# Message-passing block with a long convolution: the second pair's hand-written order, and three small steps put on GpSimd

## The chip, the cores and the metric

The kernel runs on one core of one Trainium2 chip. The metric is the device time of one execution in microseconds (us). Engines are named as in the profile: PE is TensorE, PEld its weight loads, DVE VectorE, ACT ScalarE, POOL GpSimd, and SP the queue that issues most transfers.

## The reference, cut to what matters

Sixty-four graphs of 128 nodes with 128 features each are worked on independently.

```python
h = jnp.maximum(_layernorm(x, axis=-1), 0.0)
h1 = relu(_bn(_conv1d(hT, conv1_w, 0), ...))
x_conv = relu(_bn(_conv1d(h1, conv2_w, 8), ...) + hT)        # 17 taps along the nodes
s = h @ w_se.T + b_se                                        # 3 numbers a node
sq = jnp.sum(s * s, axis=-1)
dist = sq[:, :, None] + sq[:, None, :] - 2.0 * jnp.einsum('bnd,bmd->bnm', s, s)
msg = relu(h @ w_msg.T + b_msg)
x_nmp = jnp.einsum('bnm,bmd->bnd', jnp.exp(-dist) * adj, msg)
gi, gh = concatenate([x_conv, x_nmp]) @ w_ih.T + b_ih, h @ w_hh.T + b_hh
r, z = sigmoid(gi_r + gh_r), sigmoid(gi_z + gh_z)
n = tanh(gi_n + r * gh_n)
x = x + (1.0 - z) * n + z * h
```

## The kernel before, in words

**Tiles and stages.** The 64 graphs go in eight "pairs" of eight graphs, each made of two groups of four (`GB = 4`, `PB = 8`, `NP = 8`). The code counts pairs from 0, so `s = 0` is the first pair and `s = 1` the second. A float32 product is made of three: each operand is split into a rounded high part (fp32r, written by ACT) and a low part that is the rest (a DVE subtraction of two SBUF operands); PE adds high by high, high by low and low by high (lines 1212 to 1217 and 1344 to 1351). The 17-tap convolution is done on four phases of the nodes with combined taps, as nine groups of products named g, g0, g1, a, a0, a1, b, b0, b1 (line 64), in that order.

**One pair's work.** DVE takes statistics of x (`x_stats`, `x_moments`), POOL raises the variance to the power -0.5 and makes the bias (`norm_rstd`, lines 398 to 407), ACT writes the normalised x (`x_normed`), PE transposes it (`h_transposes`), and the messages, the first convolution, the distances, the edges and the aggregation follow. The distance of two nodes is one bf16 product whose sides hold the three numbers and their squared sum, each split into three bf16 parts: `dist_sides` (lines 832 to 864) is 14 small DVE instructions that write them, `dist_transposes` (PE, line 1302) turns them, `dist_sides_out` (ACT, line 530) copies them out of PSUM, `distances` (PE, line 1314) multiplies. The convolution's sums are closed by `common_part`, `parity_part`, `conv_out` and `conv_low`. The gates of a pair are four units of two graphs: `gate_seed` (ACT, the biases into PSUM), `gru_hidden` and `gru_conv` (PE), `gates_rz` (ACT), `n_gate_in` (DVE), `gate_n` (ACT), then the state update `z_times_h`, `add_x`, `z_times_n`, `result` (DVE) on half a pair. `h_nodes` (ACT) writes the state by node that `z_times_h` reads.

**What sets the order.** Every engine's instructions stand in an order written out by hand, and each engine works strictly through its own list, waiting on semaphores. `first_pair` is such a list for pair 0 with the weights' preparation in it (transposes of the taps, differences of taps, the split of every weight group by `weights_high` on ACT and `weights_low` on DVE); it also starts pair 1. `iteration(s)` is the list for pair s together with the next pair's first stages (t = s + 1), with special cases for s = 1 (DVE lines 1126 to 1188, ACT lines 677 to 716). For s = 1 DVE runs `phase_sums` of pair 2 only after the state update of pair 0's second half (lines 1173 to 1176), and `x_stats` and `x_moments` of pair 3 after the first gates (lines 1183 to 1186). `gates_rz(1, 0)` on ACT stands behind `a1_high_sums(2)`, which reads those phase sums (lines 707 to 710).

**Queues around the change.** POOL in the kernel before does the constants, three small transfers, the powers and one addition of biases; between the powers it waits. In `first_pair` ACT's list runs `dist_sides_out(0)`, `weights_high("a0")`, `("a1")`, `("b")`, `x_normed(1, 0)`, `x_normed(1, 1)`, `weights_high("b0")` (lines 622 to 628); DVE's runs `messages(0)`, `norm_columns(1)`, the low parts of g0 and g1, `odd_differences(0)`, `dist_sides(0)`, the low part of a, `second_differences(0)`, `a1_low_phases(0)`, `common_part(0)`, the low part of a0, `x_stats(1)`, `x_moments(2, ...)`, the low part of a1 (lines 1062 to 1076). PE's list has `dist_transposes(0)` between the groups g1 and a (line 1446) and `dist_transposes(1)` between the third and the fourth graph's gates of pair 0 (line 1468).

## Time and profile before

| | us |
|---|---|
| median of 3 runs (318.15 to 318.52) | 318.49 |
| the profiled execution | 318.41 |
| its span in the profile | 316.4 |
| PE busy | 290.6 (92%) |
| DVE busy | 268.6 (85%) |
| ACT busy | 228.4 (72%) |
| POOL busy | 28.5 (9%) |
| mean granted TensorE clock | 0.981 |

The span is what the profile's rows cover; the execution's own time is 2.0 us more, outside the rows. Busy shares are means over stages that have different limits, so the rows further down are read by stage. In a row of a timeline the columns are start and duration in us, engine, line, operation and tiles, how often it runs back to back, and in brackets how long its engine stood idle before and what released it. In a row of busy times by stretch stand its start and end, its length, the busy time and number of instructions of PE, PEld, DVE, ACT and POOL, then the granted TensorE clock (1.00 is 2.4 GHz, 0.50 is 1.2 GHz), the DMA engines' share and GB/s. A duration of a short DVE or ACT instruction overlaps the next one's start by about 0.1 us.

### The profile page before, as it was taken

The page shows a single profiled execution, that of the slowest core. Times are in us where ns is not written, and L with a number is a line of the kernel's source. Part 1 is how long each engine was busy: PE and PEld are TensorE (multiplying, and loading weights), DVE is VectorE, ACT ScalarE, POOL GpSimd, SP SyncE. Part 2 cuts the span into 40 slices and gives each one's busy share as a digit, 9 for nine tenths or more (in the row PEclk, how much of TensorE's full clock was granted, in tenths as well). Part 3 has the DMA queues.
Part 4 walks back from the last instruction along what each step waited for, and adds up shares of the span by engine and source line. Part 5 has one row for each costly group of instructions (what it writes and reads, how often), then busy time and mean ns, then how long its engine had stood idle before and what let it go on. Part 6 is the DMA issues. An engine that isn't in the chain of part 4 may idle for free.

```text
span 316.4 us, 6221 instructions
## 1 busy us (share of the span) xinstructions
PE 290.6 (92%) x2110; PEld 280.9 (89%) x2110; DVE 268.6 (85%) x657; ACT 228.4 (72%) x438; POOL 28.5 (9%) x34
## 2 busy tenths in 40 slices
PE   7978679989993799999999999999999999999991
PEld 6777569979993799999999999999999999999990
DVE  6799999997786689997999799979998898876465
ACT  1766699897827586789787997799678967758241
POOL 4400400200000300040002000300013000000000
PEclk9999999999997789999999999999999999999998
DMA  6991069192194100483019310852057210001002
GB/s 208 233 211 39 1 157 225 30 219 39 33 211 124 36 2 0 105 181 114 3 41 218 108 36 0 201 141 61 0 136 162 71 33 2 0 28 42 2 0 66
DMA packets 28834, 27.86 MB, mean 88 GB/s; under 512 B 2538, under 2 KB 20468, under 8 KB 28676
## 3 DMA queue, kind: packets, MB, share of 16 engines
q1 hardware_dynamic: 27848, 27.01, 36.4%
q10 hardware_dynamic: 860, 0.40, 0.4%
q0 software_dynamic: 96, 0.07, 0.4%
q8 instruction: 17, 0.28, 0.4%
q14 instruction: 13, 0.11, 0.1%
HBM read 23.27 MB, written 4.19 MB: 87 GB/s over the span
## 4 chain that ended last, share of the span: by engine, by line
PE 63%; issue 19%; DVE 7%; ACT 6%; POOL 4%; ACTq 0%; POOLq 0%; DVEq 0%
PE banks L1213 10%; PE banks L1214 10%; PE banks L1215 10%; PE banks L1347 8%; PE banks L1348 8%; PE banks L1349 8%; PE banks L1340 4%; PE banks L1297 3%; POOL rstd L402 2%; PE banks L1268 1%; ACT x_norm L466 1%; PE banks L1320 1%; DVE h_lo L795 1%; DVE place L931 1%; DVE place L966 1%
## 5 line engine op out<-in xcount | busy, mean ns | idle before, releaser
L1213 PE MATMUL banks<-a_hi,w_hi 128*128 128x248 f32 (+2 forms) x328 | 93.5, 285 | 6.3 <-DVE w_lo L984 3.6
L1214 PE MATMUL banks<-a_lo,w_hi 128*128 128x248 f32 (+2 forms) x328 | 91.1, 278 | 0.0
L1215 PE MATMUL banks<-a_hi,w_lo 128*128 128x248 f32 (+2 forms) x328 | 91.1, 278 | 0.0
L1213 PEld LDWEIGHTS banks<-a_hi,w_hi 128*128 128x128 f32 x328 | 61.8, 189 | 8.8 <-issue 5.5
L1214 PEld LDWEIGHTS banks<-a_lo,w_hi 128*128 128x128 f32 x328 | 61.9, 189 | 0.5
L1215 PEld LDWEIGHTS banks<-a_hi,w_lo 128*128 128x128 f32 x328 | 61.8, 188 | 0.0
L586 ACT ACTIVATE banks<-gate_bias 128x512 f32<-128x512 f32 x64 | 35.2, 597 | 2.9 <-DVE place L937 2.9
L402 POOL TENSOR_TENSOR rstd<-var_eps,halves 128x8 f32<-128x8 f32 (+1 forms) x9 | 18.2, 2025 | 206.8 <-DVE var_eps L777 206.8
L561 ACT ACTIVATE conv_hi<-place 128x512 fp32r<-128x512 f32 x16 | 16.8, 1140 | 17.8 <-DVE place L918 17.8
L1347 PE MATMUL banks<-w_hi,h_hi 128*128 128x384 f32 x64 | 23.1, 361 | 6.9 <-ACT banks L586 6.9
L591 ACT ACTIVATE place<-banks 128x512 f32<-128x512 f32 (+1 forms) x33 | 19.1, 580 | 14.2 <-PE banks L1349 11.9
L1348 PE MATMUL banks<-w_lo,conv_hi 128*128 128x384 f32 x64 | 22.3, 349 | 0.0
L1348 PE MATMUL banks<-w_lo,nmp_hi 128*128 128x384 f32 x64 | 22.3, 348 | 0.0
L1347 PE MATMUL banks<-w_hi,conv_hi 128*128 128x384 f32 x64 | 22.2, 347 | 0.0
L1349 PE MATMUL banks<-w_hi,nmp_lo 128*128 128x384 f32 x64 | 22.2, 347 | 0.0
L1347 PE MATMUL banks<-w_hi,nmp_hi 128*128 128x384 f32 x64 | 22.2, 346 | 0.0
L1349 PE MATMUL banks<-w_hi,conv_lo 128*128 128x384 f32 x64 | 22.1, 346 | 0.0
L1348 PE MATMUL banks<-w_lo,h_hi 128*128 128x384 f32 x64 | 22.1, 346 | 0.0
L1349 PE MATMUL banks<-w_hi,h_lo 128*128 128x384 f32 x64 | 22.1, 346 | 0.0
L931 DVE SCALAR_TENSOR_TENSOR place<-place,banks 128x256 f32<-128x256 f32 (+1 forms) x33 | 13.5, 409 | 9.7 <-ACT place L591 9.4
L918 DVE SCALAR_TENSOR_TENSOR place<-banks,bn_scale,place 128x256 f32<-128x256 f32 x32 | 13.9, 477 | 8.3 <-PE banks L1215 7.7
L880 DVE TENSOR_TENSOR nmp_lo<-banks,nmp_hi 128x512 fp32r<-128x512 f32 x16 | 11.0, 688 | 10.5 <-ACT nmp_hi L548 10.4
(155 smaller groups left out, 708.2 us busy)
## 6 DMA issues: line engine op xcount, KB each, us to landing
adj_in<-in_adj SPq DMA_DIRECT2D x64, 256.0 KB, 6.1
place<-in_x SPq DMA_DIRECT2D x32, 64.0 KB, 2.4
out<-x_slot SPq DMA_DIRECT2D x32, 64.0 KB
out<-place SPq DMA_DIRECT2D x30, 64.0 KB
x_slot<-in_x SPq DMA_DIRECT2D x28, 64.0 KB, 2.4
place<-in_L_gnn_conv_w SPq DMA_DIRECT2D x1, 1088.0 KB, 6.7
place<-in_L_gnn_w_ih SPq DMA_DIRECT2D x1, 384.0 KB, 6.8
x_slot<-in_x ACTq DMA_DIRECT2D x4, 64.0 KB, 2.4
```

What stands on the lines that cost most here:

```text
L402: pool.tensor_tensor(rstd[t % 3][:, graphs], var_eps[:, graphs], halves[:, graphs], ALU.pow).then_inc(rstd_ready, 1)
L561: act.activation(by_node(conv_hi[:, half(k)]), conv_f[:, half(k)].rearrange("p (n b) -> p n b", b=GB), ACT.Relu).then_inc(convhi_ready, 1)
L586: act.activation(bank[gate_bank(s, b)][:, :], gate_bias[:, :], ACT.Copy).then_inc(seed_ready, 1)
L591: act.activation(t_rz[:, slots(s, u), :], gate_cols(s, u, RZ_COL, HN_COL), ACT.Tanh, scale=0.5).then_inc(rz_ready, 1)
L918: dve.scalar_tensor_tensor(to, product, bn_scale[:, 1:2], rest, ALU.mult, ALU.add).then_inc(convf_ready, 1)
L931: dve.scalar_tensor_tensor(unit_buf(s, u), t_rz[:, slots(s, u), 0:D], 1.0, gate_cols(s, u, HN_COL, GC), ALU.add, ALU.mult).then_inc(hn_rea ...
L1213: pe.matmul(out, w_hi[:, mat, :], hi, start=start, stop=False)
L1214: pe.matmul(out, w_hi[:, mat, :], lo, start=False, stop=False)
L1215: final = pe.matmul(out, w_lo[:, mat, :], hi, start=False, stop=stop)
L1347: pe.matmul(out, high, w_high, start=False, stop=False, skip_group_check=True)
L1348: pe.matmul(out, high, w_low, start=False, stop=False, skip_group_check=True)
L1349: final = pe.matmul(out, low, w_high, start=False, stop=stop, skip_group_check=True)
```

## The change

It puts three things on POOL and orders the second pair's work anew:

- `dist_sides` of pairs 0 and 1, as 21 instructions instead of DVE's 14 (a broadcast copy is split up, and the sum over three numbers is two additions); `dist_sides` of pairs 2 to 7 stays on DVE. PE's `dist_transposes(0)` and `(1)` wait for POOL's count.
- `x_moments` from pair 1 on, as eight instructions instead of seven, each time just ahead of `norm_rstd`. `x_stats` of pair s waits, from s = 2, until the moments of the pair before are made, since they share tiles.
- `norm_columns` of the second normalisation: three instructions on columns of one element.
- POOL's list becomes: `norm_columns`, `dist_sides(0)`, `x_moments(1)`, `norm_rstd` of pair 1, the addition of biases, `dist_sides(1)`, then moments and power of every later pair.
- PE: `dist_transposes(1)` moves behind the fourth graph's gates of pair 0. ACT: `gates_rz(0, 1)` moves ahead of `dist_sides_out(1)`.
- DVE gets a list `second_pair` in place of `iteration(1)`; ACT's `iteration(1)` is reordered, and half of pair 1's `h_nodes` moves into `iteration(2)`.

```diff
@@ -417,11 +420,86 @@
                                    ).then_inc(bn_rstd_ready, 1)
                 pool.wait_ge(bn_rstd_ready, 2 * i + 1)
                 pool.tensor_tensor(bn_rstd[:, col], bn_rstd[:, col], halves[:, col], ALU.pow).then_inc(bn_rstd_ready, 1)
+            def norm_columns():
+
+                col = slice(1, 2)
+                pool.wait_ge(bn_rstd_ready, 4)
+                pool.wait_ge(bn_chain, 3)
+                pool.tensor_tensor(bn_scale[:, col], vcol[:, 4:5], bn_rstd[:, col], ALU.mult).then_inc(bn_chain, 1)
+                pool.wait_ge(bn_chain, 4)
+                pool.tensor_tensor(bn_ms[:, col], vcol[:, 6:7], bn_scale[:, col], ALU.mult).then_inc(bn_chain, 1)
...
+            def dist_sides(t):
+                e = ms_b[:, :, D:D + NSE]
+                pool.wait_ge(dve_const, DVE_CONSTS)
+                pool.wait_ge(msb_ready, 3 * (t + 1))
+                wait(pool, distT_done, t)
+                pool.tensor_tensor(s_sq[:, :, :], e, e, ALU.mult).then_inc(ssq_ready, 1)
+                pool.tensor_copy(emb[:, :, 0:NSE], e).then_inc(emb_ready, 1)
+                pool.wait_ge(ssq_ready, t + 1)
+                pool.tensor_tensor(s_sq[:, :, 0], s_sq[:, :, 0], s_sq[:, :, 1], ALU.add).then_inc(two_ready, 1)
+                pool.wait_ge(two_ready, t + 1)
+                pool.tensor_tensor(emb[:, :, NSE], s_sq[:, :, 0], s_sq[:, :, 2], ALU.add).then_inc(emb_ready, 1)
+                pool.wait_ge(emb_ready, 2 * (t + 1))
+                pool.tensor_copy(emb_part[:, :, 0, :], emb[:, :, :]).then_inc(part_ready, 1)
+                pool.wait_ge(part_ready, 3 * t + 1)
+                pool.tensor_tensor(emb_rest[:, :, :], emb[:, :, :], emb_part[:, :, 0, :], ALU.subtract
+                                   ).then_inc(rest_ready, 1)
+                for k in range(3):
+                    pool.tensor_copy(dist_l[:, :, k * EMB:(k + 1) * EMB], emb_part[:, :, 0, :]).then_inc(first_in_ready, 1)
+                pool.wait_ge(rest_ready, t + 1)
+                pool.tensor_copy(emb_part[:, :, 1, :], emb_rest[:, :, :]).then_inc(part_ready, 1)
+                pool.wait_ge(part_ready, 3 * t + 2)
+                pool.tensor_tensor(emb_part[:, :, 2, :], emb_rest[:, :, :], emb_part[:, :, 1, :], ALU.subtract
+                                   ).then_inc(part_ready, 1)
+                for k in range(3, 5):
+                    pool.tensor_copy(dist_l[:, :, k * EMB:(k + 1) * EMB], emb_part[:, :, 1, :]).then_inc(first_in_ready, 1)
+                right = dist_r[:, :, 0:6 * EMB].rearrange("n b (k e) -> n b k e", k=6)
+                for k, part in ((3, 0), (4, 1), (5, 0)):
+                    pool.tensor_scalar(right[:, :, k, 0:NSE], emb_part[:, :, part, 0:NSE], 2.0, None, ALU.mult
+                                       ).then_inc(first_in_ready, 1)
+                pool.wait_ge(part_ready, 3 * (t + 1))
+                pool.tensor_copy(dist_l[:, :, 5 * EMB:6 * EMB], emb_part[:, :, 2, :]).then_inc(first_in_ready, 1)
+                for part in range(3):
+                    pool.tensor_scalar(right[:, :, part, 0:NSE], emb_part[:, :, part, 0:NSE], 2.0, None, ALU.mult
+                                       ).then_inc(first_in_ready, 1)
+                pool.tensor_scalar(dist_r[:, :, ONE_SLOT:ONE_SLOT + 3], emb_part[:, :, :, NSE], -1.0, None, ALU.mult
+                                   ).then_inc(first_in_ready, 1)
+
+            def x_moments(t):
+
+                i = t + 1
+                pool.wait_ge(stats_ready, PB * i)
+                if t == 1:
+                    pool.wait_ge(xnorm_ready, PB)
+                    pool.wait_ge(vareps_ready, 2)
+                else:
+                    pool.wait_ge(xnorm_ready, PB * t)
+                even, odd = stats[:, :, 1], stats[:, :, 4]
+                pool.tensor_tensor(halves_sum[:, :], even, odd, ALU.add).then_inc(parts_ready, 1)
+                pool.tensor_tensor(halves_diff[:, :], even, odd, ALU.subtract).then_inc(parts_ready, 1)
+                pool.tensor_tensor(sq_sum[:, :], stats[:, :, 2], stats[:, :, 5], ALU.add).then_inc(parts_ready, 1)
+                pool.wait_ge(parts_ready, 3 * (i + 1))
+                pool.tensor_tensor(diff_sq[:, :], halves_diff[:, :], halves_diff[:, :], ALU.mult).then_inc(parts2_ready, 1)
+                pool.tensor_scalar(sq_mean[:, :], sq_sum[:, :], 1.0 / D, EPS, ALU.mult, ALU.add).then_inc(parts2_ready, 1)
+                pool.tensor_scalar(neg_mean[:, :], halves_sum[:, :], -0.5, None, ALU.mult).then_inc(mean_ready, 1)
+                pool.wait_ge(parts2_ready, 2 * (i + 1))
+                pool.tensor_scalar(diff_sq[:, :], diff_sq[:, :], 0.25, None, ALU.mult).then_inc(quarter_ready, 1)
+                pool.wait_ge(quarter_ready, t)
+                pool.tensor_tensor(var_eps[:, :], diff_sq[:, :], sq_mean[:, :], ALU.add).then_inc(vareps_ready, 1)
+
+            norm_columns()
+            dist_sides(0)
+            x_moments(1)
             norm_rstd(2, 1, slice(0, PB))
             pool.wait_ge(gate_bias_in, 16 * 4)
             pool.tensor_tensor(gate_bias[:, RZ_COL:HN_COL], gate_bias[:, RZ_COL:HN_COL], hidden_bias[:, :], ALU.add
                                ).then_inc(gate_bias_ready, 1)
+            dist_sides(1)
             for t in range(2, NP):
+                x_moments(t)
                 norm_rstd(t + 1, t, slice(0, PB))
 
         @block.scalar
@@ -651,8 +729,8 @@
                 conv1_out(1, 1)
                 gate_seed(0, 4)
                 gate_seed(0, 5)
+                gates_rz(0, 1)
                 dist_sides_out(1)
-                gates_rz(0, 1)
                 gate_seed(0, 6)
                 gate_seed(0, 7)
                 gate_n(0, 0)
@@ -683,6 +761,8 @@
                 if s > 1 and ahead:
                     h_flat(t, 0)
                     h_flat(t, 1)
+                if s == 2:
+                    h_nodes(s - 1, 1)
                 g_scaled(s)
                 if s > 1:
                     h_nodes(s, 0)
...
                 if s == 1:
+                    x_normed(s + 2, 0)
+                    x_normed(s + 2, 1)
+                    conv_high(s, 0)
+                    conv_high(s, 1)
+                    a1_high_sums(t)
+                    gates_rz(s, 0)
+                    gates_rz(s, 1)
+                    gate_seed(s, GB)
+                    gate_seed(s, GB + 1)
+                    nmp_high(t, 0)
+                    gate_seed(s, GB + 2)
+                    gate_seed(s, GB + 3)
+                    nmp_high(t, 1)
+                    gate_n(s, 0)
                     h_nodes(s, 0)
+                    a1_high_phases(t)
                 else:
                     h_nodes(s, 1)
-                conv_high(s, 0)
-                conv_high(s, 1)
...
 
             def x_stats(s, k):
                 dve.wait_ge(x_in[s % 4][k], x_count(s))
+                if s > 1:
+                    dve.wait_ge(vareps_ready, s + 1)
...
@@ -1060,11 +1154,9 @@
                 a1_low_sums(0)
                 dve.wait_ge(bias_in, 32)
                 messages(0)
-                norm_columns(1)
                 weights_low("g0")
                 weights_low("g1")
                 odd_differences(0)
-                dist_sides(0)
                 weights_low("a")
                 second_differences(0)
                 a1_low_phases(0)
@@ -1072,7 +1164,6 @@
                 weights_low("a0")
                 x_stats(1, 0)
                 x_stats(1, 1)
-                x_moments(2, 2 * PB, slice(0, PB))
                 weights_low("a1")
                 odd_differences(1)
                 residual(0, 0)
@@ -1101,13 +1192,11 @@
                 conv_low(0, 0)
                 messages(1)
                 conv_low(0, 1)
-                dist_sides(1)
                 n_gate_in(0, 0)
                 phase_sums(1)
                 x_stats(2, 0)
                 x_stats(2, 1)
                 n_gate_in(0, 1)
-                x_moments(3, 3 * PB, slice(0, PB))
                 adj_transposed(1, 0)
                 adj_transposed(1, 1)
                 z_times_h(0, 0)
@@ -1120,44 +1209,72 @@
                 n_gate_in(0, 2)
                 nmp_low(1, 1)
 
+            def second_pair():
+                h_low(2, 0)
+                h_low(2, 1)
+                n_gate_in(0, 3)
+                a1_low_phases(1)
+                messages(2)
+                x_stats(3, 0)
+                x_stats(3, 1)
+                common_part(1)
+                dist_sides(2)
+                residual(1, 0)
+                residual(1, 1)
+                parity_part(1, 0)
+                z_times_h(0, 1)
+                conv_out(1, 0, 0)
+                conv_out(1, 0, 1)
+                z_times_n(0, 1)
+                phase_sums(2)
+                adj_transposed(2, 0)
+                parity_part(1, 1)
+                conv_out(1, 1, 0)
+                conv_out(1, 1, 1)
+                adj_transposed(2, 1)
+                add_x(0, 0)
+                conv_low(1, 0)
+                conv_low(1, 1)
+                masked_edges(2, 0)
+                masked_edges(2, 1)
+                result(0, 0)
+                n_gate_in(1, 0)
+                n_gate_in(1, 1)
+                a1_low_sums(2)
+                nmp_low(2, 0)
+                nmp_low(2, 1)
+                z_times_h(1, 0)
+                z_times_n(1, 0)
+                a1_low_phases(2)
+                add_x(0, 1)
+                result(0, 1)
+                n_gate_in(1, 2)
+                add_x(1, 0)
+                result(1, 0)
...
@@ -1195,7 +1300,8 @@
                 n_gate_in(s, 2)
 
             first_pair()
-            for s in range(1, NP):
+            second_pair()
+            for s in range(2, NP):
                 iteration(s)
             last = NP - 1
             z_side(last, 1)
@@ -1300,7 +1406,10 @@
                     m.then_inc(msg_done, 1)
 
             def dist_transposes(t):
-                pe.wait_ge(dist_in_ready, DIST_OPS * (t + 1))
+                if t < 2:
+                    pe.wait_ge(first_in_ready, FIRST_DIST_OPS * (t + 1))
+                else:
+                    pe.wait_ge(dist_in_ready, DIST_OPS * (t - 1))
                 pe.wait_ge(a1f_ready, 2 * t + 2)
                 if t == 0:
                     pe.wait_ge(taps_ready, 2)
@@ -1465,9 +1574,9 @@
                 conv1(1, 1)
                 gru_hidden(0, (2,))
                 gru_conv(0, (2,))
-                dist_transposes(1)
                 gru_hidden(0, (3,))
                 gru_conv(0, (3,))
+                dist_transposes(1)
                 gru_unit(0, 2)
                 distances(1, 0)
                 distances(1, 1)
```

## Rows read from the trace of the kernel before

**Rows 1.** Busy time by stretch; columns as told under the profile before.

```profile
46.62:66.80 20.18, 19.81 (x136) 19.09 (x136) 19.30 (x56) 17.42 (x33) 1.86 (x2) 1.00 0.71 151
66.80:113.17 46.37, 38.87 (x257) 37.27 (x256) 35.72 (x85) 30.96 (x60) 3.09 (x2) 0.89 0.44 95
113.17:147.07 33.90, 33.89 (x257) 33.26 (x255) 30.16 (x73) 27.70 (x53) 3.57 (x2) 1.00 0.37 85
```

**Rows 2.** Timeline of PE, 92 to 124 us.

```profile
93.43 1.95 PE L1340 MATMUL banks<-edge_m,ms_b 128*128 128x128 f32 x16
100.40 0.69 PE L1347 MATMUL banks<-w_hi,h_hi 128*128 128x384 f32 x1 [5.02 <-ACT banks L586]
...
108.38 0.44 PE L1347 MATMUL banks<-w_hi,h_hi 128*128 128x384 f32 x1 [1.91 <-ACT banks L586]
```

**Rows 3.** Busy time by stretch, 100.40 to 106.50 us.

```profile
100.40:106.50 6.10, 6.07 (x18) 5.62 (x18) 6.00 (x20) 2.34 (x6) 3.09 (x2) 0.52 0.41 114
```

**Rows 4.** Timeline of ACT, second and third pair.

```profile
82.40 2.16 ACT L586 ACTIVATE banks<-gate_bias 128x512 f32<-128x512 f32 x4
...
96.07 1.30 ACT L517 ACTIVATE a_hi<-a_f 128x1320 fp32r<-128x1320 f32 x1 [5.58 <-DVE a_f L810]
...
117.70 1.69 ACT L477 ACTIVATE place<-place,norm_bias,rstd 128x128 f32<-128x128 f32 x4
```

**Rows 5.** Timeline of DVE, second and third pair.

```profile
98.84 0.42 DVE L931 SCALAR_TENSOR_TENSOR place<-place,banks 128x256 f32<-128x256 f32 x1 [2.86 <-ACT place L591]
...
104.27 1.22 DVE L820 TENSOR_TENSOR a_lo<-a_f,a_hi 128x1024 fp32r<-128x1024 f32 x1
...
116.57 0.69 DVE L949 SCALAR_TENSOR_TENSOR place<-place 128x512 f32<-128x512 f32 x1
...
122.34 0.74 DVE L891 SCALAR_TENSOR_TENSOR place<-banks,bn_scale,place 128x512 f32<-128x512 f32 x1
```

**Rows 6.** Timeline of DVE, first pair.

```profile
19.50 1.38 DVE L827 TENSOR_TENSOR ms_b<-banks,bias_row 128x396 f32<-128x396 f32 x3
...
23.73 0.18 DVE L836 TENSOR_TENSOR s_sq<-ms_b 128x24 f32<-128x24 f32 x1
...
25.43 0.69 DVE L984 TENSOR_TENSOR w_lo<-place,w_hi 128x512 fp32r<-128x512 f32 x1
...
29.16 0.81 DVE L984 TENSOR_TENSOR w_lo<-place,w_hi 128x640 fp32r<-128x640 f32 x1
29.89 1.64 DVE L760 BATCH_NORM_STATS2 stats<-x_slot 128x6 f32<-128x128 f32 x8
...
32.31 0.82 DVE L984 TENSOR_TENSOR w_lo<-place,w_hi 128x640 fp32r<-128x640 f32 x1
33.04 1.22 DVE L992 TENSOR_TENSOR place<-place 128x1024 f32<-128x1024 f32 x1
```

**Rows 7.** Timeline of ACT, first pair.

```profile
26.02 1.57 ACT L535 ACTIVATE dist_lT<-banks 32x256 bf16<-32x256 bf16 x4
...
27.90 1.36 ACT L451 ACTIVATE w_hi<-place 128x640 fp32r<-128x640 f32 x2
...
35.19 3.19 ACT L466 ACTIVATE x_norm<-x_slot,norm_bias,rstd 128x128 f32<-128x128 f32 x8 [0.26 <-POOL norm_bias L406]
38.28 0.72 ACT L451 ACTIVATE w_hi<-place 128x640 fp32r<-128x640 f32 x1
```

**Rows 8.** Timeline of POOL.

```profile
0.86 0.10 POOL L390 MEMSET halves<- 128x8 f32 x1
...
6.44 0.20 POOL L406 TENSOR_TENSOR norm_bias<-neg_mean,rstd 128x4 f32<-128x4 f32 x1
...
32.47 2.16 POOL L402 TENSOR_TENSOR rstd<-var_eps,halves 128x8 f32<-128x8 f32 x1 [17.88 <-DVE var_eps L777]
...
61.06 1.66 POOL L402 TENSOR_TENSOR rstd<-var_eps,halves 128x8 f32<-128x8 f32 x1 [25.22 <-DVE var_eps L777]
...
102.99 2.86 POOL L402 TENSOR_TENSOR rstd<-var_eps,halves 128x8 f32<-128x8 f32 x1 [39.99 <-DVE var_eps L777]
```

105 lines of the change are left out of this document (41 added, 64 removed).

## The prediction

> **What bounds the kernel now.** I read the busy times by stretch first. From the third pair on a pair takes 33.9 us of which PE is busy 33.89; the second pair takes 46.4 us and keeps PE busy for 38.9 of them, part of it at a lower clock; the stretch ahead of it, from the first aggregation on, has PE busy for 19.8 of 20.2 us [rows 1]. So in pairs three to eight nothing that DVE, ACT or POOL does less of is worth anything. 12.5 us lie in the second pair, and time can be won or lost in the first pair, before 46.6 us.
>
> Next the timeline of PE in the second pair. PE runs through to the aggregation, then stands still for 5.02 us, again for 1.91 us, and what follows the first stop runs at a granted clock of 0.52 on the mean, mostly at 1.2 GHz: those 6.1 us do what 3.2 do at 2.4 GHz, a loss of 2.9 [rows 2, 3]. Both stops are released by ACT's gate seeds. ACT had waited 5.58 us for DVE's phase sums of the next pair, with the gates' tanh queued behind, and DVE's gate arithmetic then waited 2.86 us for that tanh [rows 4, 5].
>
> Last the first pair on DVE, ACT and POOL [rows 6 to 8]. There ACT's normalisation of pair two starts 0.26 us after POOL is ready for it, at 35.19, and the high parts of b0 go straight after it, at 38.28 [rows 7]. That is a tight chain over three engines.
>
> **The second pair's order.** DVE now makes the phase sums in the gap before the group b1 is done, and ACT's a1_high_sums no longer waits. The tanh of the first unit starts as soon as PE has closed it, which it does before the aggregation. From there ACT's tanh (0.6), two DVE instructions (about 0.85) and ACT's seed (0.6) make 2.1 us; a second tanh lies beside them on ACT. The aggregation, 1.95 us, hides this within 0.3 us [rows 2, 4, 5]. Both stops and the slow clock behind them go, and the second pair falls from 46.4 to about 34.1 us: **-12.3**.
>
> **What is late next.** The new lists push work into the third pair. After the seeds ACT runs two more seeds, two casts, a tanh, then pair two's first h_nodes (about 1.65): some 5.5 us, which end 1.9 us before PE is done with pair two (the aggregation's end at 95.4, two units of gates of 3.2 us each, 101.9, against 100.0). Only then can DVE go on: z_times_h, z_times_n, a1_low_phases (1.22), add_x, result, a pair of gate instructions, add_x, result, and the last pair of gate instructions, six of about 0.65 each, two pairs of 0.85 and 1.2, some 6.7 with what overlaps: 106.7 [rows 5]. ACT's tanh, two copies of h and the moved h_nodes follow, 3.2 us [rows 4]: 109.9. In the kernel before, z_times_h at this place started 3.4 us after PE began the third pair (116.57 against 113.17), and common_part ended 6.5 us later, just when PE's group a0 wanted it [rows 1, 5]. Now it starts 8.0 us after (109.9 against 101.9). What PE has to hide it is no more than before, so group a0 waits for about 4.5 us: **+4.5**. This number hardly depends on PE, since DVE's and ACT's lists set it.
>
> Some 4 us of it come in one piece. The trace shows a stop of 5.02 us followed by the lower clock [rows 2, 3]. A stop of 4 us has no row; its price lies between 0 and the 2.9 of that row. It is nearer to 5.02 than to none, so I take the whole: **+2.9**.
>
> **POOL in the first pair.** An unhindered POOL instruction on a few columns takes 0.10 to 0.20 us, and a dependent one comes, by my estimate, some 0.3 after the one before [rows 8]. On that, the 21 instructions of dist_sides take about 4.7 us from 20.9, the end of the message sums; DVE starts them at 23.73 now and ends at 25.5 [rows 6]. But POOL is not unhindered. The power of 128x8 takes 1.66 us at 61.06, beside transposes on DVE, and 2.16 and 2.86 at 32.47 and 102.99, where DVE had just begun an instruction with two SBUF inputs. 32.47 plus 2.16 is 1.6 after the start of DVE's next one at 33.04, and 102.99 plus 2.86 is 1.6 after the next one at 104.27 [rows 5, 6, 8]. So POOL waits until DVE's instruction of this kind ends, and one POOL instruction gets in at each such end.
>
> The Trainium skill, SBUF — State Buffer, section "Who interferes with whom", states this as a lock that whichever of the two begins first holds for its whole instruction, so that the other blocks. The waiting of POOL agrees with it; that DVE would wait for a POOL instruction in the same way is the third rival.
>
> Between 20.9 and 27.4 DVE runs seven such instructions (low parts of g0, g1 and a, three differences, a1_low_phases) with one gap of 0.9 us, in which it waits for ACT's high part of a: some 12 POOL instructions get through. From 27.4 DVE waits itself, and the last nine run freely in 1.1 to 1.8 us. I put the end at 28.8 (28.5 to 29.5), against 25.5. PE's transposes, ACT's five copies (26.02 to 28.0) and its high part of a0 (0.65) come after, so DVE's low part of a0 starts 3.1 us after POOL's end, at 31.9 where it was 29.16: +2.7. The 1.70 us of dist_sides and 0.46 of norm_columns that DVE no longer does are lost in that wait [rows 6, 7].
>
> Then the statistics of pair two end 2.7 us later, at 34.25 instead of 31.53. From there to ACT's start of the normalisation the kernel before takes 3.66 us (0.78 of moments on DVE, the power, the bias) [rows 6, 7]. The new one has eight instructions on POOL in four dependent steps, then the power and the bias, among the low part of a1, a difference of 1.22 us, a residual and the low part of b, all with two SBUF inputs. Unhindered that is 3.6 us; with one per DVE instruction I count 5.9 to 6.1. The normalisation starts at about 40.2 instead of 35.19, and the high and low parts of b0 behind it are late by the same 5.0. DVE has nothing to do in between, as its list waits there. The rest of the first pair is bound by DVE and then by PE, which has 0.4 us of waits to give; the new place of dist_transposes(1), four short transposes, costs about that much again since POOL's sides of pair two end at some 63. **+5.0** (-0.6 unhindered, +6.5 with POOL at its slowest).
>
> **Without effect.** The moments of later pairs go from DVE to POOL (0.78 us a pair) under a busy PE, and POOL has 30 us for them. x_stats' new wait is met, as the moments ahead are a pair old. SP's stores of pair one come up to 10 us later, with the next load of x behind them; that tile is read in the third pair, some 10 us after.
>
> **Sum.** The profiled execution is 318.41 (span 316.4), 0.08 below the median. 318.41 + 5.0 - 12.3 + 4.5 + 2.9 = 318.5. I forecast **318.4**, no change; 0.2% (0.64 us) is about what a measurement here can tell from none, so "the same" is 317.85 to 319.13.
>
> **Rivals.**
> 1. POOL is not held up, and its instructions pass between DVE's. For it: the waits shown are of one instruction each, never of a queue of short ones. Against it: both of POOL's long powers fit the end of a DVE instruction to 0.1 us. The first pair would then gain 0.6 instead of losing 5.0: 312.8.
> 2. The clock stays at 2.4 GHz through the wait before a0. For it: the wait is shorter than the only one that shows a fall. 315.5.
> 3. Slower: DVE waits for POOL too. Place: the two-input instructions of DVE in the first pair, from 20.9 to 40. Price: about 0.2 us for each of some 11 POOL instructions that get in between, 2.2 us: 320.6. Against it: DVE's instruction at 33.04 began 0.73 after the one at 32.31, as such instructions do, with a power on POOL between them [rows 6, 8]. It decides from 0.07 us an instruction on, which puts the forecast past 319.13.
>
> **Chances.** Forecast 0.45 (316.8 to 320), first rival 0.25, second 0.13, third 0.12, others 0.05. Faster: 0.16 of the forecast's own, the two first rivals, 0.54; the same 0.16; slower 0.30. The range from 311.5 to 321.0 takes in the first and third rival with a us beyond.
>
> **What would show it.** Right: no stop of PE near the second aggregation, 34 us for the second pair; a wait of some 4 us before a0 of the third; POOL's sides of pair one ending after 28; x_norm on ACT starting near 40; DVE idle before the low parts of a0 and b0. Wrong: POOL's 21 instructions within 5 us, x_norm at 35, or a new stop in the gates of pair two.

## The result, and the profile after

The changed kernel takes 322.25 us (median of 4 runs, 321.95 to 322.74) against 318.32 for the kernel before: ratio 1.0132, 95% interval 1.0105 to 1.0160. It is slower by 1.3%, and the forecast of 318.4 with its range to 321.0 missed it. The profiled execution has 322.74 us, with a span of 320.8.

Where the time went is read from PE. Its transposes of a pair's x open the last two stretches of [rows 1]: those of the third pair open PE's second pair, and so on.

| | before | after | forecast | measured |
|---|---|---|---|---|
| second pair begins, us | 66.80 | 75.67 | +5.0 | **+8.9** |
| second pair, us | 46.37 | 34.08 | -12.3 | **-12.3** |
| third pair, us | 33.90 | 41.28 | +4.5 and +2.9 | **+7.4** |

That makes +4.0, and 0.4 more towards the end makes the 4.4 us by which the spans differ. Busy time by stretch of the changed kernel; the first three rows answer to those of [rows 1], the last three show the wait in the third pair and what follows it:

```profile
54.66:75.67 21.01, 19.75 (x136) 19.16 (x137) 18.45 (x39) 17.76 (x34) 8.95 (x31) 1.00 0.84 168
75.67:109.75 34.08, 34.04 (x257) 33.25 (x256) 29.96 (x68) 29.10 (x56) 3.56 (x10) 1.00 0.43 90
109.75:151.03 41.28, 36.71 (x257) 35.78 (x256) 33.34 (x72) 29.32 (x58) 3.43 (x10) 0.92 0.38 89
151.03:184.91 33.88, 33.87 (x256) 33.28 (x255) 30.02 (x67) 27.67 (x53) 3.46 (x10) 1.00 0.41 94
...
121.02:124.93 3.91, 0.00 (x0) 0.03 (x1) 3.74 (x19) 1.72 (x2) 0.00 (x0) 0.80 0.00 0
124.93:128.35 3.42, 3.42 (x17) 3.33 (x18) 3.42 (x8) 1.25 (x4) 0.00 (x0) 0.50 0.01 2
128.35:131.80 3.45, 3.45 (x30) 3.42 (x29) 1.62 (x9) 1.50 (x4) 1.43 (x8) 0.73 0.00 0
```

The second pair now has PE busy for 34.04 of 34.08 us. The timeline of PE shows the same: no stop behind the aggregation at 101.46, where [rows 2] had 5.02 and 1.91, but one of 5.32 in the first pair, one ahead of the transposes of x, one of 1.25 for the second pair's sides, and one of 3.91 in the third pair.

```profile
30.24 0.29 PE L1419 MATMUL banks<-ident_b,dist_l 128*128 128x128 bf16 x1 [5.32 <-POOL dist_r L468]
...
44.93 1.12 PE L1374 MATMUL banks<-ident,x_norm 128*128 128x128 f32 x4 [3.15 <-ACT x_norm L544]
...
66.75 0.23 PE L1419 MATMUL banks<-ident_b,dist_l 128*128 128x128 bf16 x1 [1.25 <-POOL dist_r L468]
...
101.46 1.95 PE L1449 MATMUL banks<-edge_m,ms_b 128*128 128x128 f32 x16
...
124.93 0.55 PE L1319 MATMUL banks<-a_hi,w_hi 128*128 128x256 f32 x1 [3.91 <-DVE place L985]
```

The stop of 5.32 leads to POOL. Its timeline in the first pair, from the first of the sides' instructions to the second pair's norm_bias (in the kernel before DVE began the sides at 23.73 [rows 6] and was done with them at 25.5):

```profile
21.03 2.41 POOL L439 TENSOR_TENSOR s_sq<-ms_b 128x24 f32<-128x24 f32 x1 [5.47 <-DVE ms_b L921]
...
24.39 0.66 POOL L448 TENSOR_TENSOR emb_rest<-emb,emb_part 128x32 f32<-128x32 f32 x1
25.00 1.43 POOL L451 COPY dist_l<-emb_part 128x32 bf16<-128x32 bf16 x3
26.38 1.20 POOL L453 CAST emb_part<-emb_rest 128x32 bf16<-128x32 f32 x1
27.66 0.25 POOL L455 TENSOR_TENSOR emb_part<-emb_rest,emb_part 128x32 bf16<-128x32 f32 x1
...
28.17 0.82 POOL L461 TENSOR_SCALAR dist_r<-emb_part 128x24 bf16<-128x24 bf16 x3
...
29.90 0.28 POOL L468 TENSOR_SCALAR dist_r<-emb_part 128x24 bf16<-128x24 bf16 x1
35.99 1.84 POOL L481 TENSOR_TENSOR halves_sum<-stats 128x8 f32<-128x8 f32 x1 [5.80 <-DVE stats L854]
...
40.79 2.12 POOL L405 TENSOR_TENSOR rstd<-var_eps,halves 128x8 f32<-128x8 f32 x1
42.99 0.20 POOL L409 TENSOR_TENSOR norm_bias<-neg_mean,rstd 128x8 f32<-128x8 f32 x1
```

DVE's timeline beside it. s_sq ends 0.09 us after the last of three instructions with two SBUF inputs, at 23.35; halves_sum ends 0.06 after the second of two, at 37.77. The last row is z_times_h in the third pair:

```profile
20.80 1.42 DVE L1078 TENSOR_TENSOR w_lo<-place,w_hi 128x512 fp32r<-128x512 f32 x2
22.13 1.22 DVE L1086 TENSOR_TENSOR place<-place 128x1024 f32<-128x1024 f32 x1
24.25 0.69 DVE L1078 TENSOR_TENSOR w_lo<-place,w_hi 128x512 fp32r<-128x512 f32 x1 [0.90 <-ACT w_hi L529]
...
33.52 0.82 DVE L1078 TENSOR_TENSOR w_lo<-place,w_hi 128x640 fp32r<-128x640 f32 x1 [5.35 <-ACT w_hi L529]
34.27 1.64 DVE L854 BATCH_NORM_STATS2 stats<-x_slot 128x6 f32<-128x128 f32 x8
35.82 0.81 DVE L1078 TENSOR_TENSOR w_lo<-place,w_hi 128x640 fp32r<-128x640 f32 x1
36.55 1.22 DVE L1086 TENSOR_TENSOR place<-place 128x1024 f32<-128x1024 f32 x1
...
118.26 0.69 DVE L1043 SCALAR_TENSOR_TENSOR place<-place 128x512 f32<-128x512 f32 x1 [2.06 <-ACT place L555]
```

ACT stands in the first pair where [rows 7] showed it running: the copies of the sides 4.9 us later, x_norm 8.0 us later and the high part of b0 behind it by as much:

```profile
30.89 1.57 ACT L613 ACTIVATE dist_lT<-banks 32x256 bf16<-32x256 bf16 x4 [5.27 <-PE banks L1419]
...
32.76 1.35 ACT L529 ACTIVATE w_hi<-place 128x640 fp32r<-128x640 f32 x2
...
43.23 3.18 ACT L544 ACTIVATE x_norm<-x_slot,norm_bias,rstd 128x128 f32<-128x128 f32 x8 [4.80 <-POOL norm_bias L409]
46.32 0.72 ACT L529 ACTIVATE w_hi<-place 128x640 fp32r<-128x640 f32 x1
```

### The profile page after: what moved, and what is told of

Same layout as the page of the kernel before. It is cut to its first block, busy times and chain, and to the rows that moved or that the text cites. A ratio compares the mean times of both kernels' runs of the same rounds, so it can differ in the third digit from the quotient of the medians.

```text
span 320.8 us, 6255 instructions
## 1 busy us (share of the span) xinstructions
PE 292.7 (91%) x2110; PEld 283.8 (88%) x2110; DVE 260.6 (81%) x577; ACT 228.3 (71%) x438; POOL 50.7 (16%) x135
## 4 chain that ended last, share of the span: by engine, by line
PE 66%; DVE 8%; issue 7%; ACT 3%; POOL 2%; DVEq 0%; ACTq 0%
PE banks L1319 11%; PE banks L1320 11%; PE banks L1321 11%; PE banks L1456 8%; PE banks L1457 8%; PE banks L1458 8%; PE banks L1449 3%; PE banks L1403 3%; PE banks L1374 1%; PE banks L1429 1%; DVE place L1050 1%; ACT place L555 1%; DVE place L1060 1%; DVE place L1025 1%; DVE place L1043 1%
## 5 line engine op out<-in xcount | busy, mean ns | idle before, releaser
L1319 PE MATMUL banks<-a_hi,w_hi 128*128 128x248 f32 (+2 forms) x328 | 96.0, 293 | 7.0 <-DVE place L985 3.9
L1321 PE MATMUL banks<-a_hi,w_lo 128*128 128x248 f32 (+2 forms) x328 | 93.3, 284 | 0.0
L1320 PE MATMUL banks<-a_lo,w_hi 128*128 128x248 f32 (+2 forms) x328 | 93.3, 284 | 0.0
L1319 PEld LDWEIGHTS banks<-a_hi,w_hi 128*128 128x128 f32 x328 | 64.2, 196 | 8.9 <-issue 6.7
L1320 PEld LDWEIGHTS banks<-a_lo,w_hi 128*128 128x128 f32 x328 | 64.3, 196 | 0.5
L1321 PEld LDWEIGHTS banks<-a_hi,w_lo 128*128 128x128 f32 x328 | 64.1, 195 | 0.0
L481 POOL TENSOR_TENSOR halves_sum<-stats 128x8 f32<-128x8 f32 x7 | 3.1, 442 | 153.4 <-DVE stats L854 153.4
L613 ACT ACTIVATE dist_lT<-banks 32x256 bf16<-32x256 bf16 x32 | 12.0, 374 | 18.0 <-PE banks L1419 17.4
L1456 PE MATMUL banks<-w_hi,h_hi 128*128 128x384 f32 x64 | 22.4, 349 | 0.0
L1019 DVE SCALAR_TENSOR_TENSOR conv_lo<-place,conv_hi 128x512 fp32r<-128x512 f32 x16 | 17.0, 1107 | 4.9 <-ACT conv_hi L639 4.9
```

The lines of the kernel that those rows point to most:

```text
L613: act.activation(dist_lT[rows, :, q, :], bank[B_F0][rows, 0:N].bitcast(BF16).rearrange("p (k n) -> p k n", k=2), ACT.Copy).then_inc(dlT_re ...
L1019: dve.scalar_tensor_tensor(low, flat, 0.0, high.bitcast(F32), ALU.max, ALU.subtract).then_inc(convlo_ready, 1)
L1319: pe.matmul(out, w_hi[:, mat, :], hi, start=start, stop=False)
L1320: pe.matmul(out, w_hi[:, mat, :], lo, start=False, stop=False)
L1321: final = pe.matmul(out, w_lo[:, mat, :], hi, start=False, stop=stop)
L1456: pe.matmul(out, high, w_high, start=False, stop=False, skip_group_check=True)
```

## The experiments

The theory to be tried: the first pair's 8.9 us come from POOL's two lists (the sides, the moments), each slow beside DVE's instructions with two SBUF inputs, with ACT's and PE's lists queued behind; the third pair's 7.4 us come from one wait and the clock after it. All kernels below are the changed one with the edit shown, if nothing else is said. PE's stretches, those of the profiled execution (in run 1 it is 1.2 us below the median):

| kernel | second pair begins | second pair | third pair | median us | ratio to before, 95% interval |
|---|---|---|---|---|---|
| before | 66.80 | 46.37 | 33.90 | 318.3 | |
| after | 75.67 | 34.08 | 41.28 | 322.25 | 1.0105 to 1.0160 |
| 1 sides on DVE | 70.92 | 34.11 | 40.42 | 317.94 | 0.9971 to 1.0012 |
| 2 moments on DVE | 72.10 | 34.12 | 41.12 | 319.07 | 1.0014 to 1.0046 |
| 3 both on DVE | 67.32 | 34.11 | 41.26 | 314.24 | 0.9866 to 0.9918 |
| 4 POOL's work alone | 78.76 | 48.42 | 33.88 | 332.87 | 1.0448 to 1.0519 |
| 5 queues | 70.62 | 34.12 | 40.43 | 317.06 | 0.9954 to 0.9992 |
| 6 third pair | 75.82 | 34.11 | 36.70 | 318.31 | 0.9994 to 1.0025 |
| 7 both mended | 67.31 | 34.11 | 36.71 | 309.47 | 0.9711 to 0.9757 |
| 8 third pair again | 67.41 | 34.12 | 35.96 | 308.80 | 0.9686 to 0.9714 |
| 9 sums late | 67.40 | 35.68 | 36.72 | 311.12 | 0.9757 to 0.9790 |

### 1 to 3. POOL's two lists, each and both given back to DVE

```diff
             norm_columns()
-            dist_sides(0)
-            x_moments(1)
             norm_rstd(2, 1, slice(0, PB))
...
                 odd_differences(0)
+                dist_sides(0)
                 weights_low("a")
...
                 x_stats(1, 1)
+                x_moments(2, 2 * PB, slice(0, PB))
                 weights_low("a1")
```

The first run undoes the sides alone, the second the moments, the third both, each with the counts that PE and POOL wait for.

> The changed kernel (322.25 us) with one part undone: the sides of the first pair's distances are made on VectorE again, everything else stays, so GpSimd still makes the moments of x of the second pair. Theory (GpSimd's two lists are each slow beside VectorE's two-input instructions, and ScalarE's list stands behind each): the first list is worth the 5.3 us by which PE's first distance transposes came late, and about as much of it goes as the second list does not hide behind; GpSimd would begin its moments when the statistics end, at about 31.6, and wait through two VectorE instructions to about 33.9, and x_norm of the second pair would start at about 39.4 instead of 43.2 (35.2 before). So 322.25 - 3.8 = about 318.4, and PE's h_transposes of the third pair at about 71.8 instead of 75.67. Rival (the moments alone set the loss, the sides being hidden): no change, 322. Rival (the sides alone set it): -8.9, 313.4.

> The changed kernel with the other part undone: the moments of x of the second pair are made on VectorE again, the sides of the first distances stay on GpSimd. Theory: the statistics still end at 35.9, 4.0 us later than before since VectorE waits for ScalarE's w_hi behind the sides; seven VectorE instructions of 0.75 us follow, the power on GpSimd as before, and x_norm of the second pair starts at about 35.19 + 4.1 = 39.3. So about 8.9 - 4.1 = 4.8 us less than the changed kernel, near 317.5. Rival (the sides alone set the loss): no change, 322. Rival (the moments alone set it): 313.4.

> The changed kernel with both of GpSimd's lists of the first pair undone; the sides of the second pair's distances, the later moments and the new order of the second pair stay. Theory: the whole 8.9 us of the first pair comes back, PE's h_transposes of the third pair start at 66.8 +- 0.5, the second pair stays at 34.1 and the third at 41.3: 313.4 us (312.5 to 314.5). Rival (the sides of the second pair's distances or the three column operations on GpSimd hold a part of it): 315 to 318, with the start of the third pair's transposes at 68 to 71.

ACT's start of x_norm in the first, the second and the third of these runs (timelines of ACT):

```profile
38.48 3.19 ACT L543 ACTIVATE x_norm<-x_slot,norm_bias,rstd 128x128 f32<-128x128 f32 x8 [4.81 <-POOL norm_bias L409]
```

```profile
39.67 3.19 ACT L543 ACTIVATE x_norm<-x_slot,norm_bias,rstd 128x128 f32<-128x128 f32 x8 [0.26 <-POOL norm_bias L409]
```

```profile
34.70 3.19 ACT L542 ACTIVATE x_norm<-x_slot,norm_bias,rstd 128x128 f32<-128x128 f32 x8 [0.26 <-POOL norm_bias L409]
```

Against the run with both undone, the sides on POOL cost 319.07 - 314.24 = 4.8 us and the moments 317.94 - 314.24 = 3.7; together they cost 322.25 - 314.24 = 8.0. The starts of the second pair say the same with less spread: 72.10 - 67.32 = 4.78, 70.92 - 67.32 = 3.60 and, together, 75.67 - 67.32 = 8.35. So the two lists' costs add up, neither hides behind the other, and both rivals that put the loss on one list fall. (The first expectation took PE's idle time of 5.3 us for the delay of its distance transposes; they came 30.24 - 25.59 = 4.65 later than before.) The second run is 1.6 us above its expectation, which took off 4.8 us where its own start of x_norm, 39.3 for 43.2, gives 3.9; x_norm came at 39.67. The third run is 0.8 us above its expectation, within the range given there. It reaches the first aggregation 0.5 us earlier than the kernel before (46.13 against 46.62) and begins the second pair 0.5 us later; in between PE waits 1.43 us for the second pair's sides, which are still POOL's. So these sides hold 0.8 to 1.0 us of the 8.9, where the forecast had counted 0.4.

### 4. POOL's work alone, in the kernel before

This is the change without its order of the second pair: DVE's and ACT's `iteration(1)`, PE's place of `dist_transposes(1)` and ACT's of `gates_rz(0, 1)` are those of before.

```diff
-            def second_pair():
...
-            second_pair()
-            for s in range(2, NP):
+            for s in range(1, NP):
                 iteration(s)
...
+                dist_transposes(1)
                 gru_hidden(0, (3,))
                 gru_conv(0, (3,))
-                dist_transposes(1)
```

> The kernel before with nothing but GpSimd's work moved there (the sides of the first two pairs' distances, the moments from the second pair on, the columns of the second normalisation); the second pair keeps its old order on every engine. Theory: the first pair loses its 8.9 us; the second pair keeps its three stops on PE (46.4 us) and the third its 33.9, so 318.4 + 8.9 = about 327 us (325.5 to 328); VectorE's list of the second pair is shorter by the moments (0.75 us), which could give back up to 1 us. Rival (the loss in the first pair is half made up by the freed VectorE in the second pair): 322 to 324.

It is 5.9 us slower than expected, in both pairs: the second pair begins 3.1 us later than in the changed kernel and takes 2.0 us longer than in the kernel before. PE's timeline, first its wait for the second pair's sides ahead of the fourth graph's gates in the first pair, then the two stops of the second pair, the second of which was 1.91 us in [rows 2]:

```profile
66.72 0.23 PE L1384 MATMUL banks<-ident_b,dist_l 128*128 128x128 bf16 x1 [2.84 <-POOL dist_r L468]
...
111.34 0.69 PE L1421 MATMUL banks<-w_hi,h_hi 128*128 128x384 f32 x1 [5.02 <-ACT banks L664]
122.62 0.69 PE L1421 MATMUL banks<-w_hi,h_hi 128*128 128x384 f32 x1 [6.10 <-ACT banks L664]
```

POOL's sides of the second pair are ready when they were in the changed kernel (66.72 against 66.75). PE has one graph's gates less to do ahead of them here, so it waits longer, and the granted clock of the 3.4 us behind the wait is 0.61.

The first of POOL's moments of the fourth pair, which waits through three instructions of DVE (112.91 to 116.16), and ACT's x_norm between two pairs of gate seeds:

```profile
113.07 3.16 POOL L481 TENSOR_TENSOR halves_sum<-stats 128x8 f32<-128x8 f32 x1 [42.51 <-DVE stats L839]
```

```profile
120.44 1.65 ACT L544 ACTIVATE x_norm<-place,norm_bias,rstd 128x128 f32<-128x128 f32 x4 [7.07 <-POOL norm_bias L409]
121.99 1.10 ACT L664 ACTIVATE banks<-gate_bias 128x512 f32<-128x512 f32 x2
```

So the moments were not without effect on POOL: in the old order they came beside a run of DVE's instructions, and the gate seeds that PE waits for stood behind x_norm. The change's parts belong together: its new order has the statistics early in the pair and PE's distance transposes later. There the eight instructions of the fourth pair's moments take 0.20 to 0.28 us each (84.12 to 86.14), and PE's wait for the second pair's sides is 1.25 us.

### 5. POOL's work kept, nothing queued behind it that does not need it

```diff
@@ ACT, first_pair
-                dist_sides_out(0)
                 weights_high("a0")
                 weights_high("a1")
+                dist_sides_out(0)
                 weights_high("b")
+                weights_high("b0")
                 x_normed(1, 0)
                 x_normed(1, 1)
-                weights_high("b0")
@@ PE, first_pair
-                dist_transposes(0)
                 conv2_product(0, "a")
-                distances(0, 0)
-                distances(0, 1)
                 gru_transposes(0)
                 gru_transposes(1)
                 conv2_product(0, "a0")
+                dist_transposes(0)
                 conv2_product(0, "a1")
+                distances(0, 0)
+                distances(0, 1)
                 conv2_product(0, "b")
```

> The changed kernel with GpSimd's work as it is, but nothing queued behind it that does not need it: in the first pair ScalarE makes the high parts of a0 and a1 ahead of the copies of the distances' sides, and that of b0 ahead of x_norm of the second pair; PE does the transposes of the distances behind product a0 and the distances behind a1. Theory (it is the place in the lists, not the length of GpSimd's work): low part of a0 on VectorE at about 28, statistics end at about 31, moments on GpSimd from about 31 to 36.5, power and bias to 39, x_norm at about 39.2 instead of 43.2, and b0 no longer behind it: 322.25 - 4 to -6, about 317. Rival (GpSimd's two lists set the time wherever they stand, since x_norm needs both): 321 to 322.5.

As expected, 317.06, with x_norm at 38.78. The second pair begins 5.05 us earlier than in the changed kernel: so much of the 8.9 us is the place in the lists, not the length of POOL's work. Of the rest, x_norm needs both lists: POOL's sides end at 32.48 there, since the last of them took 1.98 us beside two instructions of DVE, and only then come the moments.

### 6 to 8. The third pair, and all of it together

```diff
@@ ACT, iteration
+                if s == 2:
+                    h_nodes(s - 1, 1)
                 gate_n(s - 1, 1)
...
-                if s == 2:
-                    h_nodes(s - 1, 1)
@@ DVE, iteration
-                z_side(s - 1, 1)
-                n_side(s - 1, 1)
+                if s > 2:
+                    z_side(s - 1, 1)
+                    n_side(s - 1, 1)
                 if ahead:
                     messages(t)
                     dist_sides(t)
                 common_part(s)
+                if s == 2:
+                    z_side(s - 1, 1)
+                    n_side(s - 1, 1)
```

> The changed kernel with the order of its third iteration changed alone: ScalarE makes h_nodes of the second side of the pair before (h_nodes(1,1)) ahead of gate_n(1,1) instead of behind h_flat of the next pair, and VectorE makes messages, the sides of the distances and the common part ahead of z_side(1,1) and n_side(1,1). Theory (the third pair's 41.3 us are the wait of 3.9 us ahead of product a0, which stands behind those four VectorE instructions, and a clock that the wait lowers): no wait over 0.5 us there, granted clock 0.95 or more all through the pair, the pair at 33.9 to 34.3 and the kernel at 322.25 - 7.2 = about 315. Rival (the clock falls in the third pair whatever the wait, as a late consequence of the stops of the first pair): the wait goes, the low clock stays: 318.3. Rival (what was moved back is late next, as ScalarE's h_nodes of the third pair or a gate): 319 to 322.

PE's waits in the third pair of this run, and the busy time of that stretch and the next:

```profile
115.32 0.69 PE L1407 MATMUL banks<-w_ms,x_norm 128*128 128x132 f32 x4 [0.20 <-DVE place L1031]
116.47 0.47 PE L1323 MATMUL banks<-h_hi,w_hi 128*128 128x512 f32 x1 [0.46 <-DVE h_lo L889]
126.36 0.39 PE L1323 MATMUL banks<-a_hi,w_hi 128*128 128x256 f32 x1 [0.65 <-DVE place L1001]
128.69 0.39 PE L1323 MATMUL banks<-a_hi,w_hi 128*128 128x256 f32 x1 [0.66 <-DVE place L1012]
```

```profile
109.93:146.63 36.70, 34.72 (x257) 33.47 (x256) 33.02 (x72) 29.18 (x58) 3.45 (x10) 1.00 0.42 100
146.63:180.49 33.86, 33.84 (x256) 33.27 (x255) 30.03 (x67) 27.68 (x53) 3.47 (x10) 1.00 0.41 93
```

The wait of 3.91 is gone and the clock stays at 1.00: the low clock was a consequence of that wait. But only 3.9 us come back, not 7.2; the third pair still takes 2.8 us more than the one after it. PE's four waits make 1.97 of them. Two, of 0.20 and 0.46, stood in the changed kernel too (at 115.14 and 116.29); those of 0.65 and 0.66 are new, behind what was moved back. The other 0.9 us stand in the rows as busy time of PE (34.72 for 33.84); what causes it is not shown. DVE is busy for 33.0 us here and for 30.0 in the pair after: it carries 3 us left over from the second pair. The time is the 318.3 of the first rival, but by chance, since that rival's low clock is not there. What the rows show is the third rival's mechanism, at a lower price than its 319 to 322.

The next run joins this edit with both lists given back to DVE, and the one after moves DVE's left-over work further back: add_x(1,0) and result(1,0) behind h_low, z_side(1,1) and n_side(1,1) behind parity_part(2,0), the statistics of the fifth pair behind conv_out.

> The new order of the second pair without its two costs: the first pair's two lists on VectorE (as in the run with both undone) and the third iteration's order mended (as in the run of the third pair). Theory: 318.4 - 12.3 (second pair), and the first and the third pair as before: about 306 us (305 to 307.5), faster than both kernels. Rival (the second pair's gain is only a shift of work into the third pair, and comes back as waits there or later): 311 or more.

> The last mended kernel (309.47 us) with VectorE's third iteration changed once more: add_x(1,0) and result(1,0) go from the end of the second pair's list behind h_low of the fourth pair's columns, z_side(1,1) and n_side(1,1) go from ahead of the residuals to behind parity_part(2,0), and the statistics of the fifth pair behind conv_out. Theory (the 2.8 us that the third pair still has over 33.9 are its four short waits for VectorE: 0.20 and 0.46 us at messages and h_low, 0.67 each at parity_part and conv_out): the waits go, the third pair takes 34.0 to 34.4 instead of 36.7, and the kernel about 307.0 us. Rival (h_nodes of the third pair on ScalarE or the edges become late instead): 308.5 or more, with a new wait at the gates' seeds or at the aggregation.

309.47 us: 2.7% faster than the kernel before, though 3.5 above the expectation, of which the third pair's rest makes 2.8 and the first pair 0.5. The last move gains 0.7 us and not 2.5: the four waits go, and three others come (0.21, 0.84 and 0.43 us, for the common part, conv_out and conv_low). So the time is its rival's (308.5 or more), but the new waits stand at other places than that rival named. DVE is busy for 32.75 of this pair's 35.96 us; that its work itself leaves PE no cover would fit, and was not tried apart. 308.80 us is the best of the study, 3.0% faster than before.

### 9. One move of the second pair undone

In the kernel of both mended:

```diff
                 z_times_n(0, 1)
-                phase_sums(2)
                 adj_transposed(2, 0)
...
                 conv_low(1, 1)
+                phase_sums(2)
                 masked_edges(2, 0)
```

> The kernel of both mended (309.47 us) with one move of the second pair undone: VectorE makes phase_sums of the third pair behind conv_low(1,1) again, instead of ahead of the first transpose of the edges. Theory (the second pair's gain comes from ScalarE's a1_high_sums no longer waiting for these sums with the gates' tanh behind it): a1_high_sums starts at about 93.1 instead of 89.46, the first tanh of the gates about 2.1 us later, and PE stops for about 2 us at the aggregation or the gates behind it: 311 to 312.5. Rival (the order of ScalarE's own list is what counts, and the sums are hidden in either place): 309.5.

311.12 against 309.47, as expected. ACT's a1_high_sums waits 3.58 us for the sums and starts at 93.29 instead of 89.46, and the first gate seeds behind it come 1.67 us later (96.02 against 94.35). PE waits 0.59 us at the aggregation, for the masked edges that DVE now makes behind the sums, and 0.71 for a gate seed after it. That is the mechanism of the forecast, but only 1.6 of the 12.3 us (35.68 against 34.11); the rest of the gain is in the order of the other moves, which was not taken apart.

### 10 and 11. What POOL waits for

s_sq reads 3 of every 132 columns and halves_sum 1 of every 6, while the power of [rows 8] reads columns side by side. Two kernels with probes ahead of both tell whether that makes the difference; the probes' results go to a tile that nothing reads. The second kernel has a power of 128x8 in the place of each.

```diff
+            pool.memset(probe_in[:, :], 1.0).then_inc(probe_set, 1)
             norm_columns()
+            pool.wait_ge(probe_set, 1)
+            pool.wait_ge(msb_ready, 3)
+            pool.tensor_tensor(probe_out[:, 0:PB * NSE], probe_in[:, :], probe_in[:, :], ALU.mult).then_inc(probe_set, 1)
             dist_sides(0)
+            pool.wait_ge(stats_ready, 2 * PB)
+            pool.tensor_tensor(probe_out[:, PB * NSE:PB * NSE + PB], probe_in[:, 0:PB], probe_in[:, PB:2 * PB], ALU.add
+                               ).then_inc(probe_set, 1)
             x_moments(1)
```

> The changed kernel with two probes on GpSimd, both with contiguous operands and otherwise as the instructions that they stand ahead of: a product of 128x24 ahead of s_sq (which reads 3 of every 132 columns and took 2.41 us, through three VectorE instructions) and a sum of 128x8 ahead of halves_sum (which reads 1 of every 6 and took 1.84 us, through two). Theory (an instruction with contiguous operands gets in at the first boundary between two VectorE instructions, one with strided operands does not): the first probe ends by 21.6, the second at the end of the low part of a1, 0.65 to 0.85 us after its start. Rival (the form of the operands does not matter; which boundaries are open depends on VectorE's instructions alone): the first probe ends near 23.4 as s_sq did, the second 1.8 us after its start, and s_sq and halves_sum behind them take 0.2 us.

> The kernel of the two probes with a power of 128x8 (about 1.67 us when nothing holds it up) in the place of both. The product and the sum got in only where VectorE's run of two-input instructions ended. Theory A (that holds for every GpSimd instruction of the kind): the first power starts its work when VectorE's run ends, near 23.5, and ends near 25.0; the second starts its work near 38.2 and ends near 39.7. Theory B (a power gets in at the first boundary between two VectorE instructions, as the one of the kernel before seemed to): the first ends near 23.2, the second near 38.5.

Timeline of POOL with the product and the sum (322.75 us, one run), then with two powers (324.74 us, one run):

```profile
21.18 2.41 POOL L500 TENSOR_TENSOR probe_out<-probe_in 128x24 f32<-128x24 f32 x1 [5.47 <-DVE ms_b L931]
23.56 0.22 POOL L442 TENSOR_TENSOR s_sq<-ms_b 128x24 f32<-128x24 f32 x1
...
36.38 1.84 POOL L503 TENSOR_TENSOR probe_out<-probe_in 128x8 f32<-128x8 f32 x1 [5.81 <-DVE stats L864]
38.18 0.20 POOL L484 TENSOR_TENSOR halves_sum<-stats 128x8 f32<-128x8 f32 x1
```

```profile
21.01 3.83 POOL L500 TENSOR_TENSOR probe_out<-probe_in,halves 128x8 f32<-128x8 f32 x1 [5.47 <-DVE ms_b L931]
...
36.93 3.31 POOL L503 TENSOR_TENSOR probe_out<-probe_in,halves 128x8 f32<-128x8 f32 x1 [5.80 <-DVE stats L864]
```

My theory of the operands falls: the probes take 2.41 and 1.84 us as s_sq and halves_sum did, which now take 0.22 and 0.20. Nor is it the operation: a power waits there as well, for 2.17 and 1.65 us beyond the 1.66 that it takes unhindered [rows 8], and ends at 24.84 and 40.24, near the 25.0 and 39.7 of theory A. It is the place among DVE's instructions.

## Why the prediction was wrong, point by point

**POOL in the first pair: the term that was mis-sized, +5.0 forecast, +8.9 measured.** The place, the engines and the chain were right: POOL held up by DVE, ACT's copies and high parts behind the sides, x_norm behind the moments, b0 behind x_norm; runs 1 to 3 and 5 show each link. The step that failed is "one POOL instruction gets in at each such end". It was read from two powers of [rows 8] and held for neither s_sq, which waited through three DVE instructions, nor halves_sum, which waited through two. Ten of the sides' 21 instructions were through at 27.6, where the forecast had some twelve at 27.4. The last eleven, with POOL running freely, took 2.5 us (27.66 to 30.18), where it gave nine 1.1 to 1.8: the tensor_scalar on 128x24 takes 0.27 us and comes singly, and the price taken was that of other forms. The sides ended at 30.2 for 28.8, and from the end of the statistics to x_norm it took 7.3 us for 5.95. With 0.2 between the two that makes x_norm 3.0 us later than forecast, at 43.23 for 40.2.

The last 0.8 us are a second mis-sized term, the second pair's sides, which the forecast had at nothing on balance (0.4 us of waits to give against about as much of cost). From x_norm to the first aggregation both kernels take 11.43 us (35.19 to 46.62, 43.23 to 54.66), although the granted clock was 1.00 there before and is 0.50 to 0.55 from 44.5 to 51.4 now; the time there is the same at either clock. The 0.8 lie behind the aggregation, in the stretch of 21.01 us that took 20.18 [rows 1], at a granted clock of 1.00, where PE stands 1.25 us for POOL's sides. These took 5.85 us (60.84 to 66.69) and ended at 66.7, for some 63 in the forecast.

The Trainium skill, SBUF — State Buffer, section "Who interferes with whom", has the block last until the first instruction finishes. Here POOL did wait, for the rest of one instruction in places (emb_rest, 0.66 us), but through three in another (2.41 us): by the traces the rule gives only the least of it. Nor did a POOL instruction that got in always hold DVE for its whole length: the power of the kernel before, which ended at 34.63, ran beside DVE's instruction from 33.04 [rows 6, 8], and that took 1.22 us, as much as the one of its form at 22.59 with POOL idle.

**The second pair, -12.3.** Right, 46.37 to 34.08. Run 4 shows that the new order makes it, and run 9 confirms one of its moves.

**The third pair, +4.5 and +2.9.** Right in the sum (7.4), in the place (3.91 us ahead of a0, behind two short waits of 0.66 together) and in the cause: z_times_h began 118.26 - 109.75 = 8.5 us into the pair, forecast 8.0. Run 6 shows that the clock follows the wait. The price of the clock is not a fixed one. Behind a wait of 3.89 to 3.92 us the pair took 41.1 to 41.3 us in the changed kernel and in runs 2 and 3, but 40.4 in runs 1 and 5. In the changed kernel the granted clock behind it was 0.50 for 3.42 us and 0.73 for 3.45, in run 1 0.53 and 0.97 for 3.40 each: a loss of 2.6 and of 1.7 us (estimates from these rows), for the 2.9 of the forecast. What the forecast did not say is that DVE has 3 us more to do in this pair wherever they stand, so that a better order gives back 4.6 to 5.3 of the 7.4 us of that pair (41.28 against 36.70 and 35.96).

**Without effect.** The moments of later pairs on POOL are without effect in the new order, and not in the old one, as run 4 shows.

**The rivals.** The first (POOL not held up) and the second (clock stays at 2.4 GHz) did not come true. Nor did the third at its price. DVE can wait for POOL, as the last section shows, but its instruction at 36.55 began 0.73 us after the one at 35.82 with halves_sum waiting, as in [rows 6], and its list from 35.82 to 41.30, beside POOL's moments, takes 5.48 us for the 5.49 of the kernel before (32.31 to 37.80). Beside the sides, from 24.25 to 27.43, it takes 3.18 for 3.07 (25.43 to 28.50): 0.1 us, not 2.2. The slower side came by the forecast's own mechanism, larger than its upper bound of +6.5.

## What to carry to other kernels

Work given to an engine that another one holds up is not priced by its instructions' lengths, nor by one hold-up each: look for the longest unbroken run of the other's instructions at that place, and for what is queued behind the helper on all engines. Before giving it work on a chain over several engines, move everything in their lists that does not need the result ahead of the wait; that was worth 5 of 9 us here. An order that empties one pair of stops by pushing work into the next should be checked for the next pair's own cover: here 12.3 us were won and 7.4 given back, most of which two edits of the next pair's lists recovered.
